# A CIN tower on one core: step 0's second layer in column halves, a new order of the first layers, and the last pair's MLP placed among the last tile's

### Which function is being tuned?

```python
# e: [2048, 32, 16], gathered from 32 embedding tables by ids
def cin(x0, W0, W1, W2):
    xk, outs = x0, []
    for W in (W0, W1, W2):                  # W: [32, hk_1, 64]
        xk = relu(einsum('bmd,bhd,mhk->bkd', x0, xk, W))
        outs.append(sum(xk, axis=2))
    return concatenate(outs, axis=1)        # [2048, 192]
h = concatenate([cin(e, W0, W1, W2), dense_ctx], axis=1)     # 208 columns
h = maximum(h @ W_top1 + b_top1, 0)         # 512
h = maximum(h @ W_top2 + b_top2, 0)         # 256
y = h @ W_top3                              # [2048, 1], all float32
```

### Which lines change?

The second layer of step 0 is made in two column halves. The first half's products use a ring of 20 half slots and start from the first half of step 0's first layer (`acc0`); the first layer of the second half goes to `acc2` and is made ahead of chunk 6 of the first half. VectorE makes all 16 chunks of this layer; GpSimd makes none. The order of the layers is now (step, layer) = (0,1), (0,2), (1,1), (2,1), (1,2), (3,1), ... instead of (0,1), (1,1), (0,2), (2,1), (1,2), ... The first layer of step 1 is made around the third layer of step 0, and that of step 2, now by VectorE alone, inside the second layer of step 1. At the end the MLP of the last pair of tiles keeps its parts 0 and 1; its second layer is cut into pieces in a bank of its own, two of them behind chunk 10 of the last third layer and the rest around the first layer of the last tile's MLP, and its last layer stands ahead of the last tile's. The last tile's first layer is contracted in two passes over its rows. Matmuls that only kept TensorE busy are left out but for the first four.

```diff
-L0_OF_1_AFTER = 10, 13
-L0_OF_2_AFTER = 7
-DVE_L0_OF_2_BEFORE = 2
+GROUPS_OF_HALVES = [(0, 3), (3, 3), (6, 2), (8, 3), (11, 3), (14, 2)], \
+                   [(0, 2), (2, 2), (4, 2), (6, 2), (8, 3), (11, 3), (14, 2)]
+L0_OF_HALF_1_BEFORE = 6
+L0_OF_2_BEFORE = 11
...
-BUSY_BETWEEN, BUSY_BEHIND = 2, 4
-BUSY_AT_END = 2, 1
-LAST_PAIR_AFTER = {1: 0, 9: 1}, {4: 2, 12: 3}
+BUSY_BEHIND = 4
+LAST_PAIR_AFTER = {1: 0, 9: 1}
+LAST_PAIR_2_AFTER = 10
...
+ORDER = [(0, 1), (0, 2), (1, 1), (2, 1)] + [x for s in range(2, STEPS) for x in ((s - 1, 2), (s + 1, 1))]
+ORDER[-1] = STEPS - 1, 2
...
                 pool.wait_ge(l0_used, 2 * s)
-                if s == 2:
-
-                    pool.wait_ge(l0_made_by_dve, l0_by_dve(2))
...
-                for c in (0, 2) if s > 2 else (2,):
+                for c in 0, 2:
                     nc.gpsimd.tensor_tensor(p_l0[:, c:c + 2, :], spread[:, s % 3, c:c + 2, :],
                                             q, ALU.mult).then_inc(l0_made, 2)
...
             gathers(0, 3 * XI)
-            product(0, 1)
+            product(0, 2)
             gathers(3 * XI, 3 * XI + THEN)
             product(1, 1)
-            gathers(3 * XI + THEN, gathers_before(1) + THEN)
-            for s in range(1, STEPS):
+            gathers(3 * XI + THEN, gathers_before(2))
+            product(2, 1)
+            for s in range(2, STEPS):
                 n = gathers_before(s)
                 if s + 1 < STEPS:
                     first_layer_products(s + 1)
-                if s > 1:
-                    gathers(n, n + THEN)
+                gathers(n, n + THEN)
                 product(s - 1, 2)
-                gathers(n + THEN, n + 2 * THEN if s > 1 else n + 3 * THEN)
+                gathers(n + THEN, n + 2 * THEN)
                 if s + 1 < STEPS:
                     product(s + 1, 1)
-                gathers(n + 2 * THEN if s > 1 else n + 3 * THEN, n + XI)
+                gathers(n + 2 * THEN, n + XI)
             product(STEPS - 1, 2)
...
+            def x1_half(acc, h):
+                act.wait_ge(l0_used, h + 1)
+                for b in range(2):
+                    for to in 0, K:
+                        last = nc.scalar.activation(of_block(xa[to:to + K, :], b)[:, h],
+                                                    halves(acc[b * K:(b + 1) * K, :])[:, h], ACT.Relu)
+                last.then_inc(x1a_ready, 1)
+                if h == 0:
+                    half_squares(0, 1)
+                for b in range(2):
+                    lo, hi = acc[b * K:b * K + FIELDS, :], acc[b * K + FIELDS:(b + 1) * K, :]
+                    for q in range(Q):
+                        last = nc.scalar.activation(of_block(xb[q * FIELDS:(q + 1) * FIELDS, :], b)[:, h],
+                                                    halves(hi if q % 2 == 0 else lo)[:, h], ACT.Relu)
+                last.then_inc(x1b_ready, 1)
+                cols = slice(h * BLK // 2, (h + 1) * BLK // 2)
+                last = nc.scalar.activation(out_l[:, 0, cols], acc[:, cols], ACT.Relu)
+                if h == 1:
+                    last.then_inc(out_ready[0], 1)
...
-            for b in range(2):
-                act.wait_ge(x_stored, 32 * (b + 1))
-                load_half_by(act, 0, b, ACT_QUADS)
-                if b == 1:
-                    load_tiles_by(act, 0, NA, NT - NA, ACT_QUADS, b_loaded[0])
-                half_squares(0, b)
+            act.wait_ge(x_stored, 32)
+            load_half_by(act, 0, 0, ACT_QUADS)
+            load_b_of_0_by(act, 0, half_b_loaded)
+            half_squares(0, 0)
+            act.wait_ge(x_stored, 64)
+            load_half_by(act, 0, 1, ACT_QUADS)
             act.wait_ge(w_loaded, LOADED)
-            x1_a(0)
-            x1_s(0)
-            out_0(0)
-            for s in range(STEPS):
+            x1_half(acc0, 0)
+            x1_half(acc2, 1)
+            store_half_by(act, 1, 1, half_stored_by_act)
+            half_squares(1, 0)
+            x2_a(0)
+            act.wait_ge(half_stored_by_act, 32)
+            load_half_by(act, 1, 1, ACT_QUADS)
+            load_tiles_by(act, 1, NA, NT - NA, ACT_QUADS, b_loaded[1])
+            x2_b(0)
+            half_squares(1, 1)
+            x2_s(0)
+            out_1(0)
+            for s in 1, 2:
+                if s == 2:
+                    squares(2)
+                x1_a(s)
+                x1_s(s)
+                out_0(s)
+                if s == 1:
+                    x1_b(1)
+            for s in range(2, STEPS):
                 x1_b(s)
-                if s >= 1 and copied(s - 1, 2):
-                    x2_s(s - 1)
+                x2_s(s - 1)
...
             x2_s(STEPS - 1)
             x2_a(STEPS - 1)
             mlp_pair(LAST_GROUP - 1, 1)
             out_2(STEPS - 2)
             x2_b(STEPS - 1)
-            mlp_pair(LAST_GROUP - 1, 2)
             out_1(STEPS - 1)
             sums_0(STEPS - 1, 1)
-            mlp_pair(LAST_GROUP - 1, 3)
             move_z01(TILES - 1)
             out_2(STEPS - 1)
             move_z2(TILES - 1)
-            for part in range(3):
-                mlp_single(LAST_GROUP, part)
+            n = mlp_before(LAST_GROUP - 1) + 2
+            evict(acc0, n + 1, h1_of_last, range(H1 // P), bt1, P)
+            evict(acc1[0], n + 2, h2, (0, 1), bt2, 2 * P)
+            evict(acc0, n + 3, h2_of_last, range(H2 // P), bt2, P)
+            store_y(acc1[1], n + 4, LAST_GROUP - 1, y_row, 2 * P)
+            store_y(acc0, n + 5, LAST_GROUP, y_of_last, P)
             act.wait_ge(y_stored, 16 * (LAST_GROUP + 1))
...
+            def half_products(h, c, n):
+                if c == 0:
+                    dve.wait_ge(x1a_ready, h + 1)
+                if c <= NA < c + n:
+                    dve.wait_ge(*((half_b_loaded, 16 * Q) if h == 0 else (b_loaded[0], 16 * Q)))
+                if c == NT:
+                    dve.wait_ge(x1b_ready, h + 1)
+                if DVE_BEFORE[h, c + n - 1] > 0:
+                    dve.wait_ge(dve_used, DVE_BEFORE[h, c + n - 1])
+                to, tile, x = DVE_SLOT[h, c], c % NT, xa if c < NT else xb
+                cols = slice(h * BLK, (h + 1) * BLK)
+                nc.vector.tensor_tensor(half_slots[:, to:to + n, :], spread[:, 0, tile:tile + n, cols],
+                                        over(x[:, cols], n), ALU.mult).then_inc(dve_made, n)
...
             first_layer_half(0, 0, 0, CP)
-            first_layer_half(0, 1, 0, CP // 2)
-            first_layer_half(0, 1, CP // 2, CP // 2)
-            for s in range(STEPS):
+            for h in range(2):
+                for c, n in GROUPS_OF_HALVES[h]:
+                    if h == 0 and c == L0_OF_HALF_1_BEFORE:
+                        first_layer_half(0, 1, 0, CP // 2)
+                        first_layer_half(0, 1, CP // 2, CP // 2)
+                    if h == 1 and c == NT:
+                        sums(0, 0)
+                    half_products(h, c, n)
+            first_layer_half(1, 0, 0, CP)
+            for c, n in GROUPS_L2:
+                if c == NT:
+                    first_layer_half(1, 1, 0, CP // 2)
+                    first_layer_half(1, 1, CP // 2, CP // 2)
+                layer2(0, c, n)
+            for c, n in GROUPS_L1:
+                if c == NT:
+                    sums(1, 0)
+                if c == L0_OF_2_BEFORE:
+                    first_layer_of_2()
+                layer1(1, c, n)
+            for s in range(2, STEPS):
                 for c, n in GROUPS_L1:
                     if c == NT:
                         if not sums_by_act(s):
                             sums(s, 0)
-                        if s >= 2 and not sums_1_by_act(s - 2):
+                        if not sums_1_by_act(s - 2):
                             sums(s - 2, 1)
-                    if s == 0 and c == L0_OF_1_AFTER[0] + 1:
-                        first_layer_half(1, 0, 0, CP)
-                    if s == 0 and c == L0_OF_1_AFTER[1] + 1:
-                        first_layer_half(1, 1, 0, CP // 2)
-                        first_layer_half(1, 1, CP // 2, CP // 2)
                     layer1(s, c, n)
-                if s >= 2:
-                    sums(s - 2, 2)
-                if s >= 1:
-                    for c, n in GROUPS_L2:
-                        if s == 1 and c == DVE_L0_OF_2_BEFORE:
-                            first_layer_of_2()
-                        layer2(s - 1, c, n)
+                sums(s - 2, 2)
+                for c, n in GROUPS_L2:
+                    layer2(s - 1, c, n)
...
+            def layer1_half(h, c):
+                pe.wait_ge(dve_made, DVE_NUMBER[h, c])
+                for b in range(2):
+                    last = nc.tensor.matmul(halves(acc1[0][b * K:(b + 1) * K, :])[:, h], w1_s[:, c, :],
+                                            half_slots[:, DVE_SLOT[h, c], b * BLK // 2:(b + 1) * BLK // 2],
+                                            start=c == 0, stop=c == CL - 1)
+                last.then_inc(dve_used, 1)
...
```

(143 more changed lines are left out.)

216 lines of the change are left out of this document (98 added, 118 removed).

### What does the profiler show before the change?

How to read it: one execution, slowest core, us unless ns; L and a number is a source line. 1 busy time by engine, 2 the same in 40 slices (tenths; PEclk the granted TensorE clock), 3 DMA queues, 4 the chain that set the end, 5 groups by cost and what they waited for, 6 DMA issues and landing times.

```text
span 1161.6 us, 17890 instructions
## 1 busy us (share of the span) xinstructions
PE 1109.1 (95%) x5342; PEld 386.6 (33%) x5342; DVE 1089.6 (94%) x469; ACT 971.5 (84%) x4471; POOL 916.2 (79%) x639
## 2 busy tenths in 40 slices
PE   0788999999999999999999999999999999999998
PEld 0222223333333333333333333333333333333333
DVE  1678999999999999999999999999999999999994
ACT  0345458998999989998999989999899989999864
POOL 6778878888888888888888888888888888885410
PEclk9988999999999999999999999999999999999999
DMA  6788478666678866766787666688766667876200
GB/s 148 192 204 182 100 150 176 146 138 141 143 148 172 176 145 134 153 144 145 168 176 154 144 143 135 145 169 176 158 136 141 148 141 165 177 155 145 51 1 1
DMA packets 78194, 167.47 MB, mean 144 GB/s; under 512 B 22057, under 2 KB 39746, under 8 KB 78098
## 3 DMA queue, kind: packets, MB, share of 16 engines
q1 hardware_dynamic: 59328, 157.78, 62.0%
q0 software_dynamic: 16384, 4.23, 3.9%
q10 hardware_dynamic: 2386, 4.34, 1.3%
HBM read 157.88 MB, written 8.40 MB: 143 GB/s over the span
## 4 chain that ended last, share of the span: by engine, by line
PE 84%; ACT 5%; DVE 4%; DMA 2%; issue 2%; POOL 1%; ACTq 1%; SPq 0%; DVEq 0%
PE acc L898 79%; PE acc L995 4%; DVE p_dve L793 4%; POOL x_rows L404 1%; ACT xb L492 1%; DMA spread<-x_of_steps 1%; ACT out_l L558 1%; ACT x_s L480 1%; DMA x_of_steps<-x_rows 1%; PE acc L1002 1%; ACT xb L472 1%; PE acc L1046 0%; DMA x_rows<-in_table,ids_s 0%; ACT xa L463 0%; ACT out_l L546 0%
## 5 line engine op out<-in xcount | busy, mean ns | idle before, releaser
L898 PE MATMUL acc<-p_dve,w_s 128*64 128x512 f32 x3840 | 859.0, 598 | 17.9 <-DVE p_dve L793 17.2
L404 POOL DMA_INDIRECT x_rows<-in_table,ids_s x512 | 495.0, 967 | 146.6 <-issue 130.1
L793 DVE TENSOR_TENSOR p_dve<-spread,xb 128x3072 f32<-128x3072 f32 (+2 forms) x225 | 566.5, 2571 | 4.5 <-issue 2.3
L793 DVE TENSOR_TENSOR p_dve<-spread,xa 128x2048 f32<-128x2048 f32 (+1 forms) x192 | 495.4, 2633 | 15.9 <-ACT xa L486 10.8
L898 PEld LDWEIGHTS acc<-p_dve,w_s 128*64 128x64 f32 x3840 | 274.3, 138 | 567.6 <-issue 489.2
L420 POOL TENSOR_TENSOR p_l<-spread,q_tile 128x2048 f32<-128x2048 f32 x59 | 268.4, 4577 | 11.4 <-DMA q_tile<-x_of_steps 9.6
L492 ACT ACTIVATE xb<-x_s 32x1024 f32<-32x1024 f32 x244 | 248.7, 1019 | 31.9 <-DVE p_dve L793 28.9
L480 ACT ACTIVATE x_s<-acc 64x512 f32<-64x512 f32 x256 | 151.1, 590 | 65.6 <-PE acc L898 60.4
L431 POOL TENSOR_TENSOR p_pool<-spread,x_s 128x1024 f32<-128x1024 f32 x64 | 152.6, 2385 | 56.3 <-PE acc L898 55.3
L558 ACT ACTIVATE out_l<-out_l 128x16 f32<-128x16 f32 x896 | 178.2, 200 | 0.7
L546 ACT ACTIVATE out_l<-out_l 128x16 f32<-128x16 f32 x896 | 177.5, 199 | 0.0
(11 more groups left out here) (33 smaller groups left out, 265.4 us busy)
## 6 DMA issues: line engine op xcount, KB each, us to landing
spread<-x_of_steps SPq DMA_DIRECT2D x244, 512.0 KB, 17.0
q_tile<-x_of_steps SPq DMA_DIRECT2D x120, 128.0 KB
x_rows<-in_table,ids_s POOLq DMA_INDIRECT x512, 4.4
x_of_steps<-x_rows SPq DMA_DIRECT2D x60, 128.0 KB
spread<-x_of_steps ACTq DMA_DIRECT2D x4, 512.0 KB, 11.6
spread<-x_of_steps SPq DMA_DIRECT2D x6, 256.0 KB, 4.9
w_s<-in_w SPq DMA_DIRECT2D x2, 512.0 KB, 6.9
spread<-x_of_steps SPq DMA_DIRECT2D x8, 128.0 KB, 3.3
```

What stands on the lines that cost most here:

```text
L404: nc.gpsimd.indirect_dma_start(out=x_rows[:, s % 2, i * DIM:(i + 1) * DIM], out_offset=None, in_=table, in_offset=bass.IndirectOffsetOnAxi ...
L793: nc.vector.tensor_tensor(p_dve[:, to:to + n, :], spread[:, s % 3, tile:tile + n, :], over(x[:], n), ALU.mult).then_inc(dve_made, n)
L898: last = nc.tensor.matmul(halves(acc[b * K:(b + 1) * K, :]), w, of_block(prod, b), start=start, stop=stop)
```

### How long did it take before?

| | |
|---|---|
| time, median of 3 | 1160.31 us (1159.09 to 1162.02) |
| the profiled execution: time, span | 1163.38 us, 1161.6 us |
| busy, share of the span | PE 95%, DVE 94%, ACT 84%, POOL 79% |
| GpSimd's gathers | 512, 967 ns each |
| third-layer and second-layer matmuls on `p_dve` (L898) | 3840 records, 859.0 us |
| mean DMA rate | 144 GB/s |

### Did it help?

Change in run time: -0.24%.

The changed kernel takes 1158.02 us (median of 20 executions, 1154.79 to 1162.05), the one before 1160.69 us (20 executions). The ratio is 0.9976, 95% interval 0.9966 to 0.9985: faster by 0.24%, 2.7 us, where 11 us were forecast. Its profiled execution has a span of 1157.9 us and reported 1160.98 us.

The account below looks back on a forecast made before the run. TensorE was taken as the limit once full, with VectorE at about 99% beside it; 1160.3 less 8 us at the start and 4 us at the end gave 1148.3, with slips 1149 us, range 1142.5 to 1156.5.

Parts of the forecast that it names:

- 8 us from the start: Start: step 2's second layer on VectorE, at 112.19 us before, was to begin at 100 to 105 us; counted 8 us.
- 4 us from the end: End: 3.5 us from the last pair's MLP and 0.6 us from the last tile's first layer, together 4 us.
- VectorE's lead: End: VectorE's last product ends at 1146.09, TensorE is busy until 1150.92; the lead was to allow 3.5 us.
- The 0.6 us from the last tile's MLP: End: half of the last tile's first layer is done ahead, giving 0.6 us.
- The first step of it: Start: with column halves, VectorE's first second-layer products come from about 33 us instead of 41.91, 9 us earlier.
- the rival: Smaller pieces idle TensorE, its clock falls, first layers wait for GpSimd, start gives back all and more: 1164 us; slower 0.04.
- the new wait: Start, about 55 us: step 0's third layer needs its whole second layer, a new wait of 1 to 3 us.

Follow-up runs that it names:

- the ring that goes on: The changed kernel with one edit, the last third layer starting at ring slot 5 instead of slot 0: 1156.85 us, ratio 0.9963.
- the b tiles early: The changed kernel with b tiles of step 0's first column half filled at the very start from the weights in DRAM: 1158.85 us, ratio 0.9978.

### Why was the prediction wrong?

The forecast was 1149 us: 8 us from the start, 4 us from the end. Measured were 1158.02 us against 1160.69. The direction was right, and both terms were too large; some 9 us are missing.

**The end, forecast -4 us, came out between 0.0 and +1.7 us. This is the main cause of the small gain that the runs show, 4 to 5.7 of the 9 us.** The forecast took 3.5 us of MLP matmuls out of the last third layer and gave them to the time in full, "as much as VectorE's lead allows". Two things in that step were wrong.

The larger one is the ring of ten slots through which VectorE hands its products to TensorE. The kernel before took the slots in turn; the changed one starts every third layer at slot 0. The last two layers are both third layers, so the last one starts in the five slots that were just filled. VectorE stood 2.18 us for the first of them, and TensorE, with less to do, then waited 0.89 and 2.13 us for VectorE. From VectorE's start of the last step's second layer to the end it took 68.04 us before, and 69.70 and 68.03 us in two profiles of the changed kernel. With the last layer's slots moved on by five, one line, the same stretch took 66.13 us. So the restart costs 1.9 us (68.03 - 66.13), and 3.6 us when TensorE's clock falls in the gaps: granted 0.89 over 16 us in one profile, 1.00 in the other, behind the same waits. In whole executions the one line gave 3.7 us where the b tiles of step 0's first half were filled early in both kernels (1158.85 to 1155.16 us, intervals apart), and 1.2 us on the changed kernel itself (1156.85 us, intervals overlapping).

The smaller one is the lead. It was read at VectorE's last product, which ended 4.8 us before TensorE did. The products that count are the first ones behind the point where the matmuls were taken out: in the kernel before, the first group from `xb` was ready at 1139.9 us and TensorE came to it at about 1142.1 (worked out from the group that starts at 1140.35, two chunks of 0.86 us on), a lead of 2.2 us. With 3.5 us taken out, even the ring that goes on leaves a wait of 1.35 us there, as measured. So on that ring the whole change at the end is worth 1.9 us (68.04 to 66.13), half of the forecast. With the end of the kernel before put back, and the slots as changed, the stretch took 68.93 us.

**The 0.6 us from the last tile's MLP** didn't come either. From TensorE's last third-layer matmul to the end it took 10.7 us before (1150.92 to 1161.6) and 10.9 us now (1147.01 to 1157.9): the half of the first layer done ahead saves 1 us, but the pair's pieces laid into the two waits are 1.45 us each and run past them.

**The start, forecast -8 us, measured -5.4 us between the two profiles**, at the first product of step 2's second layer (112.19 to 106.83). The first step of it missed: VectorE's first product was to come at 33 us and came at 37.80. The first column half was there at 26.66 + 2.29 us and contracted by about 32.5; but ScalarE's copies of it began at 36.23, when its loads of the second half had been issued, which stand ahead of them in its program. The Trainium skill ("TensorE: Matmul & The Clock Gate", the table ahead of its first section) lists the queues of ScalarE, VectorE and GpSimd as strict FIFOs, first in, first out. By that rule the copies can't pass the loads, and the trace agrees. These loads wait for the second half's store, issued at 30.82 us instead of 26.12, because the first half's b tiles now move at the same time as its gathers. With these tiles filled earlier from elsewhere the two stores stood 9.5 us apart instead of 15.5. That run delayed the first half by 3.8 us, so the price of this step in the final time wasn't isolated, and the copies ahead of the loads weren't tried.

**GpSimd stood in the rival only, and had no term in the sum.** It was the next limit. The product for step 0's third layer needs a copy that comes late, so GpSimd stood still for 6.86 us and then for 3.84, with 24 gathers to make before its product for step 2. In the changed kernel's own two profiles this cost little: TensorE didn't wait for that product in one and waited 1.22 us in the other, where the middle of the kernel took 981.37 and 981.83 us. In two runs where VectorE was earlier against GpSimd (with the ring that goes on, and with the b tiles early) TensorE waited for it 2.74 us, and the middle took 983.56 us: what a faster start gained was lost there. With gathers moved into the two waits, and the ring that goes on, the product was ready 10 us before TensorE took it, the middle took 981.41 us, and the kernel 1154.12 us, against 1157.36 for the changed kernel on the same chip and 1156.85 with the ring alone on another.

**The starting point was a long execution.** The profile of before has a span of 1161.6 us, with a granted clock of 0.60 from 70 to 80 and 0.75 from 90 to 100 us; 22 other executions of that kernel had a median span of 1158.95. So part of the 5.4 us is against lost time that a typical execution doesn't have. The spans put it at about 2.6 us, and the trace shows a place for it: from 96.50 us on twenty records took 7.18 us where twenty take 4.51 at the full clock, 2.67 us, ahead of the first layer of step 2 whose copies the first product of its second layer waits for. No second trace of that kernel confirms it. The start's gain would then be about 3 us (an estimate, 5.4 less 2.6), and with an end of 0 to +1.7 us the sum lies between 1 and 3 us; 2.7 us were measured. By the same estimate 5 of the start's 8 us are missing, as much as at the end, but no run here puts more than a part of them back.

What held: the steady middle took 981.37 us in both kernels, so start and end could be priced apart; the new wait where step 0's third layer needs its whole second layer was there (1.55 us, forecast 1 to 3). The rival way, in which GpSimd stands still for the third layer's product and is then waited for, happened in part: it stood still, and the start gave back up to 2.2 us of the middle in two of the altered kernels, not all and more.

### What carries over to other kernels?

When a ring's slots are numbered by kind of work and not by turn, look at the places where the same kind comes twice in a row, above all at the end: there the second piece asks for the slots filled last while others stand empty, here five of ten. Before counting matmuls out of a stretch as time, find what the engine will wait for once they are gone, and read the other engine's lead at that place and not at its last product (here 2.2 us and 4.8). And when a chain is shortened, look at every engine's queue for work in order that now stands behind a later event: here ScalarE's copies behind a load, and GpSimd's gathers behind a copy.

### What did the runs show of the hardware?

TensorE's granted clock varied between executions of one kernel behind the same waits. In the last third layer, after waits of 0.70, 0.89 and 2.13 us, twelve records took 4.49 us in one execution of the changed kernel and 2.80 us in another. Near 95 us, after a wait of 1.92 us, sixteen records took 5.19 us in the one (94.46 to 99.65) and 3.48 us in the other (95.27 to 98.75), and VectorE's wait at the start of step 2's second layer was 2.55 us and 0.85 us, 1.7 us apart. The spans of 20 executions of the changed kernel ran from 1152.9 to 1160.0 us. A difference of 2 us is thus not to be read from two profiles' spans. The stretches between the marks can be compared: the middle took 981.35 to 981.41 us in five of the eight profiles (in one of them TensorE waited 1.03 us for GpSimd's product), 981.83 us in a sixth, where it waited 1.22 us, and 983.56 us in the two where it waited 2.74 us.
